# Graph attention with sixteen heads: the VectorE side work changes places, ScalarE compares further ahead, the TensorE head loop is unrolled

### What is the reference?

```python
def _L0_gnn_ref(x, adj, W_seq, a1, a2, W_out, b_out):      # N = 4096, D_IN = 1024, H = 16, DH = 64
    seq = (x @ W_seq).reshape(N, H, DH)
    score1 = jnp.einsum('nhd,d->hn', seq, a1)
    score2 = jnp.einsum('nhd,d->hn', seq, a2)
    scores = score1[:, :, None] + score2[:, None, :]
    scores = jax.nn.leaky_relu(scores, negative_slope=0.2)
    scores = scores + (1.0 - adj)[None, :, :] * -65500.0
    attn = jax.nn.softmax(scores, axis=-1)
    hidden = jnp.einsum('hij,jhd->ihd', attn, seq).reshape(N, D_IN)
    return jax.nn.elu(hidden @ W_out + b_out)

out = _layernorm(x + _L0_gnn_ref(x, adj, ...), axis=-1)
```

### Which lines change?

VectorE's side work changes places: `chunk` stands beside pairs 3 to 9 and `combine` beside pairs 10 to 15 (parts 2 and 3 together, and 4 and 5). ScalarE's `early` covers pairs 0 to 5 of the next block. The two f16 halves move from `ev` into `vbuf`, so `evacuate` waits for `hout_made` in place of `hid_stored`, and two VectorE instructions (`combine` part 6 and `chunk` part 1) wait for `hid_stored`. SyncE's order in a step is: the stage load, the store, the row load. TensorE's loop over heads is written out sixteen times; the loop over four parts stays.

```diff
+EARLY = 6
-        hid_part = [ev.rearrange("p t b c -> p t (b c)").bitcast(F16)[
-            :, :, 2 * V1 + i * DH:2 * V1 + (i + 1) * DH] for i in range(2)]
+        hid_part = [vbuf.rearrange("p t c -> p (t c)").bitcast(F16)[
+            :, i * BLK * DH:(i + 1) * BLK * DH].rearrange("p (k d) -> p k d", d=DH) for i in range(2)]
...
+            def next_stage(g, head, part):
+                wait_alone(sp, "sp", s.rhs_made, g + 5)
+                load_stage(head, part)
+
+            def steps(g, head, part, slot, nxt):
+                next_stage(g, *nxt)
+                store_hidden(head, part, g - 1)
+                next_row(g, slot)
+
+            next_stage(0, 1, 1)
+            next_row(0, 0)
             with sp.Fori(0, H - 2) as hd:
                 for b in range(NB):
-                    g, c = hd * NB + b, b + 5
-                    next_row(g, b % 2)
-                    wait_alone(sp, "sp", s.rhs_made, g + 5)
-                    load_stage(hd + c // NB, c % NB)
-                    store_hidden(hd, b, g)
-            for g in range(G - 2 * NB, G - 1):
+                    c = b + 6
+                    steps(hd * NB + b + 1, hd, b, (b + 1) % 2, (hd + c // NB, c % NB))
+            for g in range(G - 2 * NB + 1, G):
+                if g + 5 < G:
+                    next_stage(g, (g + 5) // NB, (g + 5) % NB)
+                store_hidden((g - 1) // NB, (g - 1) % NB, g - 1)
                 if g + 2 < G:
                     next_row(g, g % 2)
-                if g + 5 < G:
-                    sp.wait_ge(s.rhs_made, g + 5)
-                    load_stage((g + 5) // NB, (g + 5) % NB)
-                store_hidden(g // NB, g % NB, g)
...
             def evacuate(g):
                 if not isinstance(g, int) or g > 0:
-                    act.wait_ge(s.hid_stored, 2 * g * DMA)
+                    act.wait_ge(s.hout_made, g)
...
-            early, late = range(4), range(4, NQ)
-            pairs(0, 0, 0, late)
+            early, late = range(EARLY), range(EARLY, NQ)
+            pairs(0, 0, 0, range(4, NQ))
...
                 elif step == 6:
                     dve.wait_ge(s.mix_step, at + 5)
+                    if not isinstance(g, int) or g > 0:
+                        dve.wait_ge(s.hid_stored, 2 * g * DMA)
                     nc.vector.tensor_copy(hid_part[0], ev[:, :, 0, 0:DH]).then_inc(s.mix_step, 1)
...
                     if br:
                         dve.wait_ge(s.v_step, at + 5)
+                    elif not (isinstance(c, int) and c < NB + 2):
+                        dve.wait_ge(s.hid_stored, 2 * (c - NB - 1) * DMA)
...
             def beside(q, done, new):
+                if new is not None:
+                    at = q - (AHEAD if done is not None else AHEAD + 6)
+                    for n in {0: [0], 1: [1, 2], 2: [3], 3: [4], 4: [5, 6], 5: [7], 6: [8]}.get(at, []):
+                        chunk(n, *new)
                 if done is not None:
-                    if AHEAD <= q < AHEAD + 3:
-                        combine(q - AHEAD, *done)
-                    elif q == AHEAD + 3:
-                        combine(3, *done)
-                        combine(4, *done)
-                    elif AHEAD + 3 < q <= AHEAD + 6:
-                        combine(q - AHEAD + 1, *done)
...
+                    for n in {10: [0], 11: [1], 12: [2, 3], 13: [4, 5], 14: [6], 15: [7]}.get(q, []):
+                        combine(n, *done)
...
-            with pe.Fori(0, H // 2) as hp:
-                for par in range(2):
-                    with pe.Fori(0, NB) as b:
-                        g = (2 * hp + par) * NB + b
-
-                        chunk_made(hp, par, 0)
...
+            for head in range(H):
+                par = head % 2
+                with pe.Fori(0, NB) as b:
+                    g = head * NB + b
+                    pe.wait_ge(s.rhs_made, NB * head + 1)
```

More of the change, by code:

```diff
@@ L978, in mm @@
                                         skip_group_check=True)
-            def chunk_made(hp, par, c):
-                wait_alone(pe, "pe", s.rhs_made, NB * (2 * hp + par) + c + 1)
             def whole_pairs(q0, h, par, start, stop):
@@ L995, in _ @@
             pe.wait_ge(s.first_made, 2)
-            with pe.Fori(0, H // 2) as hp:
-                for par in range(2):
-                    with pe.Fori(0, NB) as b:
-                        g = (2 * hp + par) * NB + b
-                        chunk_made(hp, par, 0)
[L1002 to L1005, removed]
-                        last.then_inc(s.neg_used, 1)
[L1007 to L1024, removed]
@@ new lines, in _ @@
+            for head in range(H):
[3 more added lines that the diff above has]
+                    pe.wait_ge(s.rhs_made, NB * head + 1)
+                    wait_alone(pe, "pe", s.neg_made, NQ * g + 2)
+                    for h in range(2):
+                        wait_alone(pe, "pe", s.bank_free, 2 * g + h + 1)
+                        last = whole_pairs(0, h, par, True, False)
+                    last.then_inc(s.neg_used, 1)
+                    for q in range(2, NQ - 2):
+                        sl = q % RING
+                        if q % (NQ // NB) == 0:
+                            pe.wait_ge(s.rhs_made, NB * head + q * NB // NQ + 1)
+                        wait_alone(pe, "pe", s.pos_made, NQ * g + q + 1)
+                        for jj in range(2):
+                            for k in range(BLK):
+                                last = mm(k, state, sl, jj, par, 2 * q + jj, 0, False, False)
+                        wait_alone(pe, "pe", s.neg_made, NQ * g + q + 1)
+                        for jj in range(2):
+                            for k in range(BLK):
+                                last = mm(k, neg, sl, jj, par, 2 * q + jj, 1, False, False)
+                        last.then_inc(s.neg_used, 1)
+                    wait_alone(pe, "pe", s.neg_made, NQ * (g + 1))
+                    for h in range(2):
+                        last = whole_pairs(NQ - 2, h, par, False, True)
+                        last.then_inc(s.bank_ready, 1)
```

### Where does the old version spend its time?

One profiled execution on the slowest core, in us unless ns is written; L12 is line 12 of the kernel. 1 busy time (PEld: TensorE's weight loads), 2 busy tenths in 40 slices (PEclk: granted clock), 3 DMA queues, 4 the chain that ended last, 5 costly groups with the idle time before them and its releaser, 6 DMA issues.

```text
span 2881.8 us, 95293 instructions
## 1 busy us (share of the span) xinstructions
PE 2666.2 (93%) x37132; PEld 2272.8 (79%) x37132; DVE 2427.8 (84%) x4504; ACT 2105.3 (73%) x2030; POOL 134.7 (5%) x149
## 2 busy tenths in 40 slices
PE   7999997999999999999999998999999899999998
PEld 4555555999898899899998998999899899954443
DVE  6878778989898889889998999889898988866666
ACT  6666666888887888788887888788888888922222
POOL 1431003000000000000000000000000000000000
PEclk9999998999999999999999999999999999999999
DMA  7776662111111111111111111111111111075554
GB/s 220 195 181 178 152 149 70 34 38 30 32 33 42 30 31 34 41 32 30 35 41 32 30 34 40 33 31 33 32 41 31 33 31 34 15 189 153 152 153 124
DMA packets 319628, 205.46 MB, mean 71 GB/s; under 512 B 280849, under 2 KB 281361, under 8 KB 315281
## 3 DMA queue, kind: packets, MB, share of 16 engines
q1 hardware_dynamic: 298512, 127.21, 17.4%
q0 software_dynamic: 7040, 41.95, 7.2%
q10 hardware_dynamic: 13824, 33.56, 3.0%
HBM read 164.13 MB, written 55.31 MB: 76 GB/s over the span
## 4 chain that ended last, share of the span: by engine, by line
PE 38%; issue 27%; DVE 27%; ACT 3%; DVEq 2%; DMA 2%; POOL 1%; ACTq 0%; SPq 0%; POOLq 0%
PE ps L975 28%; DVE state L682 8%; DVE neg L710 4%; DVE state L695 3%; PE ps L909 3%; PE ps L911 3%; PE ps L910 3%; DVE rhs L777 2%; DVE vbuf L767 2%; ACT state L477 2%; DVE rhs L774 1%; PE ps L922 1%; DVE ev L731 1%; DVE ev L742 1%; DVE ev L750 1%
## 5 line engine op out<-in xcount | busy, mean ns | idle before, releaser
L477 ACT ACTIVATE state<-s1row,s 128x1024 int8<-128x1024 f32 x1536 | 1606.2, 1137 | 50.9 <-issue 27.3
L975 PE MATMUL ps<-rhs,state 128*128 128x130 f16 x16384 | 1232.0, 221 | 146.7 <-DVE neg L710 120.3
L975 PE MATMUL ps<-rhs,neg 128*128 128x130 f16 x16384 | 1233.5, 221 | 14.7 <-DVE neg L710 13.1
L975 PEld LDWEIGHTS ps<-rhs,state 128*128 128x128 fp8e4 x16384 | 1010.9, 98 | 161.1 <-issue 156.4
L975 PEld LDWEIGHTS ps<-rhs,neg 128*128 128x128 fp8e4 x16384 | 1011.7, 98 | 22.8 <-issue 21.1
L695 DVE SCALAR_TENSOR_TENSOR state<-state,adjT 128x512 uint32<-128x512 uint32 x1024 | 706.5, 690 | 82.5 <-ACT state L477 74.8
L710 DVE TENSOR_SCALAR neg<-state 128x1024 uint16<-128x1024 uint16 x1024 | 427.0, 422 | 0.1
L682 DVE TENSOR_SCALAR state<-s1row,s 128x1024 uint8<-128x1024 f32 x512 | 383.8, 750 | 33.7 <-issue 33.7
L502 ACT ACTIVATE ev<-ps 128x1040 f32<-128x1040 f32 x128 | 132.8, 1037 | 280.0 <-PE ps L975 280.0
L909 PE MATMUL ps<-w_hi,xT_hi 128*128 128x512 f16 x512 | 195.1, 381 | 16.9 <-DVE xT_lo L564 15.2
L909 PE MATMUL ps<-o_w,hT_hi 128*128 128x512 f16 x512 | 194.7, 380 | 4.3 <-DMA hT_lo<-hid_d 4.3
(11 more groups left out here) (91 smaller groups left out, 1695.9 us busy)
## 6 DMA issues: line engine op xcount, KB each, us to landing
adj_in<-in_adj POOLq DMA_DIRECT2D x32, 1024.0 KB, 9.4
s1row<-s_d SPq DMA_DIRECT2D x63, 512.0 KB, 3.7
xin<-in_x SPq DMA_DIRECT2D x32, 512.0 KB, 9.1
seq_d<-seq_o ACTq DMA_DIRECT2D x64, 256.0 KB, 3.9
hid_d<-ev SPq DMA_DIRECT2D x128, 128.0 KB, 2.7
xres<-in_x SPq DMA_DIRECT2D x32, 512.0 KB, 5.0
out<-ybuf ACTq DMA_DIRECT2D x32, 512.0 KB, 5.0
stage<-seq_d SPq DMA_DIRECT2D x60, 256.0 KB, 2.9
```

Of the source, the lines that this page charges most:

```text
L477: nc.scalar.activation(state[:, slot, jj, :].bitcast(I8), s1row[:, slot_row, :], ACT.Sign, scale=-1.0, bias=ns2[:, head, j:j + 1]).then_in ...
L975: return nc.tensor.matmul(ps[:, k, br * V2:(br + 1) * V2], m[:, sl, jj, k * P:(k + 1) * P].bitcast(F8), rhs[:, par, j, br, :], start=start ...
```

### How fast was the old version?

| | us |
|---|---|
| median of three runs (2877.63 to 2884.33) | 2881.61 |
| the profiled execution | 2883.48 |
| its span, first to last instruction | 2881.8 |
| busy in the span: TensorE matmul / weight load / VectorE / ScalarE | 2666.2 / 2272.8 / 2427.8 / 2105.3 |

### What was expected?

The prediction took a ring of waits through ScalarE, VectorE and TensorE as the bound. Attention, 2053.2 us, falls by 147.8 to 1905.4, the output loses 8, giving 2742 us; own range 2725 to 2765, 8 in 10: 2712 to 2800.

### Faster or slower?

New time over old: 0.9561, so faster.

| us | before | after |
|---|---|---|
| median (lowest to highest) | 2882.48 (2877.63 to 2884.33) | 2755.97 (2746.91 to 2762.33) |
| the profiled execution | 2883.48 | 2756.75 |
| attention, first to last matmul | 2053.2 | 1918.2 |
| from attention's end to the span's end | 346.9 | 354.7 |

The ratio is 0.9561, with a 95% interval of 0.9532 to 0.9591: 4.4% faster, and 14 us above the forecast of 2742. Attention gave 135.0 us, the output phase took 7.8 back, and 0.4 went ahead of attention; that makes the 126.8 between the spans of the two profiled executions (2881.8 and 2755.0).

The account below looks back on a forecast made before the run.

Parts of the forecast that it names:

- The ring: A block's cycle: evacuation, comparison, VectorE's stretch to `neg` of pair 15, TensorE's last two pairs; 31.15 us, falling to 28.75.
- Ordinary blocks at TensorE's pace: In attention's blocks without a loop jump, TensorE's own work becomes the longest limit, and a block falls to 29.2 us.
- The plain waits in place of `chunk_made` are met long before: nothing: On TensorE, replacing the waits for the values' chunks by plain waits was to change no time.
- What stays: Loop jumps of VectorE and ScalarE still reach TensorE: 2.0 us each, 28 us for 14; bounds nothing and 38.
- I take the full clock: TensorE's clock in attention: no time lost to its lower level; at the old share, 18 us more.
- TensorE's loop: At TensorE's jumps back to the next pair of heads, seven waits of up to 4.0 us go.
- a rival: In attention TensorE is the bound already; only its seven stalls go, some 26 us, giving 2856 us; chance 0.04.
- The store in `vbuf`: VectorE's two new waits for `hid_stored`, at `combine` part 6 and `chunk` part 1, are already met: nothing.
- the evacuation's wait: ScalarE's `evacuate` waiting for `hout_made` of the block before costs nothing; ScalarE comes 0.5 us early.
- Block 0 and the tail: Attention's first block stays at 37.8 us; the output's later `o_w` load costs 8 us, bounds nothing and 11.
- The sum: Attention takes 37.8 + 63 x 29.2 + 28 = 1905.4 us; 139.8 less after the output's loss, so 2742 us.

### Why was the prediction right here and wrong there?

- **The ring.** Held. VectorE's stretch is 21.14 us where 21.2 was worked out. With comparisons alone moved, blocks take 30.22, and with four pairs ahead 32.22 at full clock; the ring gave 30.2 and 32.3 ahead of the runs. With five pairs ahead they take 29.72, which it gives only once the late pair is named rightly. The Trainium skill (Perfetto Trace Analysis, section Identifying the Most-Contended Engine) says to optimize the engine of highest occupancy first. Read as the prediction reads it, that work off TensorE then brings nothing, it misses here: ScalarE's order alone brought 59 us.
- **Ordinary blocks at TensorE's pace.** Predicted 29.2, measured 29.04: 63 blocks at 0.16 make 10.1 us. I had read the pace from the last head of the kernel before, where the counted waits still stand. So "The plain waits in place of `chunk_made` are met long before: nothing" was a little wrong: with counted waits put back, a block takes 29.14 on average. That is 0.09 of the 0.16; the rest is not accounted for.
- **What stays: the step that failed.** "2.0 us each reach TensorE. 14 x 2.0 = 28" was measured as 457.1 - 14 x 29.04 = 50.5. Two terms were missing. First, VectorE's waits grew from 34.2 to 44.4 us, 10.2 more, as the row load now starts behind the store and is in flight when VectorE jumps, and the fetch of code starts later. I had asked only whether the load still comes in time for ScalarE, and put SyncE's new order at nothing. Second, "I take the full clock": seven times a stretch at the lower clock follows the standstill, 1.7 us each, 12 together, within the 18 that I had as a bound. 28 + 10.2 + 12 = 50.2. With the load first and at full clock a jump of VectorE costs 2.0 to 2.3 us, and ScalarE's alone, in block 57, 1.65, so the price of the jump itself was about right.
- **TensorE's loop.** The seven waits went, and no head stalls. But the "some 26 us" at which a rival prices them hold in neither kernel: alone on the kernel before the edit costs 9 us, on top of the other edits it brings 42.
- **The store in `vbuf`, the evacuation's wait.** Nothing that the waits show, as predicted: `hid_d` releases no VectorE instruction.
- **Block 0 and the tail.** 37.8 us as predicted. The tail grew by 7.8 us for a predicted 8; TensorE waits 11.68 for a predicted 12, and with the loads first the 7.8 come back with 4.8 more.
- **The sum.** -10.1 for ordinary blocks and +22.5 for jumps, with some rounding, take attention from 1905.4 to 1918.2. The ring was right, and the loop jumps were mis-sized. That the total is off by only 14 us is in part luck, as the two errors have opposite signs.

Open stays what decides whether a standstill of 2 to 3 us is followed by the lower clock. Length alone does not: in the changed kernel TensorE's gap in the block at 1596.28 was 2.40 us and the lower clock followed; in the block at 1716.81 it was 2.40 with one of 0.45 besides, and it did not.

### What carries over to other kernels?

Where several engines are each near 90% busy, follow one block round from wait to wait before believing any share: here an order of comparisons on ScalarE was worth 59 us of TensorE's time. What an edit to one engine's waits is worth can change once the ring that holds that engine has been opened: the same unrolling cost 0.3% before and gained 1.5% after. And when a transfer is moved, ask not only whether it still lands in time, but also what else on the chip it is now in flight beside.

### What did the runs show of the hardware?

- A loop jump of VectorE waits 2.6 us, and 3.4 on average, up to 4.1, with a 512 KB load in flight. ScalarE's jump waits 1.7 to 2.2, TensorE's 3.55 to 4.05.
- Code fetched at a jump goes as DMA packets on queues of kind `instruction`; with the load in flight the packet at VectorE's jump started 1.03 to 2.08 us into the wait, without it 0.45 to 0.76.
- Waits of TensorE that are met long before are not free if each also counts: the 0.09 us a block above, on average.
- Standstills of 2 to 3 us can cost more than their length: in 6 of the changed kernel's 14 jump blocks the lower clock added 1.7 us (in one of them twice that), in the kernel with four pairs ahead 52 of the 63 blocks after block 0 paid it, and in the fully written-out kernel none of them.
